# Cross-attention of a decoder on one core: the work of eight batches laid out as one stream of head slots

**Profile.** One profiled execution on the slowest core, in us unless ns is written; L12 is line 12 of the kernel. 1 busy time (PEld: TensorE's weight loads), 2 busy tenths in 40 slices (PEclk: granted clock), 3 DMA queues, 4 the chain that ended last, 5 costly groups with the idle time before them and its releaser, 6 DMA issues.

```text
span 877.0 us, 16800 instructions
## 1 busy us (share of the span) xinstructions
PE 663.1 (76%) x4797; PEld 510.8 (58%) x4798; DVE 495.0 (56%) x1716; ACT 331.7 (38%) x801; POOL 254.7 (29%) x312
## 2 busy tenths in 40 slices
PE   4888964788888886998987876737703999999950
PEld 2566642566566563665775644416503999999940
DVE  3688854666666663454776367777602444444428
ACT  1344433355555543563221566634200333223310
POOL 4212121232222213231003013352375233322334
PEclk9999986799999997899999999977555999999985
DMA  9300002222222211940000000008522122212226
GB/s 281 75 1 1 0 1 86 85 86 87 73 79 76 76 43 49 342 122 0 1 1 0 1 1 2 1 1 281 190 102 84 57 61 64 66 56 66 61 89 202
DMA packets 64403, 64.69 MB, mean 74 GB/s; under 512 B 11912, under 2 KB 58715, under 8 KB 64349
## 3 DMA queue, kind: packets, MB, share of 16 engines
q1 hardware_dynamic: 59884, 55.41, 20.8%
q0 software_dynamic: 4464, 8.63, 2.8%
HBM read 34.76 MB, written 18.17 MB: 60 GB/s over the span
## 4 chain that ended last, share of the span: by engine, by line
PE 32%; issue 10%; DVE 9%; POOL 8%; DMA 1%; ACT 1%; POOLq 1%; DVEq 1%; SPq 0%; ACTq 0%
PE bank L2052 9%; PE bank L2063 9%; POOL slots L2251 3%; POOL work L1837 3%; DVE work L1760 2%; PE bank L1226 2%; PE bank L1592 2%; PE bank L1234 1%; PE bank L2043 1%; PE bank L1217 1%; PE bank L284 1%; DVE work L2225 1%; POOL work L260 1%; PE bank L1242 1%; POOLq L2313 1%
## 5 line engine op out<-in xcount | busy, mean ns | idle before, releaser
L260 POOL TENSOR_TENSOR work<-work,minus_half 128x2 f32<-128x2 f32 x48 | 34.3, 717 | 206.9 <-DVE work L229 206.7
L2102 ACT ACTIVATE work<-bank,early 128x128 f32<-128x128 f32 x180 | 51.5, 368 | 112.1 <-PE bank L2052 112.1
L2052 PE MATMUL bank<-early 128*128 128x128 f32 x720 | 90.4, 280 | 1.1 <-DVE early L2204 1.1
L2263 POOL DMA_INDIRECT results<-work x45 | 52.8, 1173 | 119.8 <-DVE work L2215 119.1
L2052 PEld LDWEIGHTS bank<-early 128*128 128x128 f32 x720 | 86.6, 197 | 1.5 <-DVE early L2204 1.5
L2063 PE MATMUL bank<-work 128*128 x360 | 85.3, 379 | 0.0
L1041 ACT ACTIVATE work<-bank 128x384 f32<-128x384 f32 x128 | 59.8, 492 | 40.9 <-PE bank L941 39.8
L284 PE MATMUL bank<-ident,work 128*128 128x128 f32 x256 | 43.5, 298 | 40.1 <-DVEq L2313 17.8
L2063 PEld LDWEIGHTS bank<-work 128*128 128x128 f32 x360 | 64.8, 190 | 7.5
L284 PEld LDWEIGHTS bank<-ident,work 128*128 128x128 f32 x256 | 31.9, 152 | 50.6 <-DVEq L2313 19.0
L241 DVE TENSOR_SCALAR work<-x,work 128x256 f32<-128x256 f32 (+1 forms) x96 | 43.0, 490 | 28.8 <-POOL work L260 28.5
(11 more groups left out here) (320 smaller groups left out, 1570.5 us busy)
## 6 DMA issues: line engine op xcount, KB each, us to landing
work<-work SPq DMA_DIRECT2D x192, 64.0 KB, 2.6
work<-in_L_ffn_w SPq DMA_DIRECT2D x2, 3584.0 KB, 24.9
slots<-work SPq DMA_DIRECT2D x1, 5805.0 KB, 34.1
early<-slots SPq DMA_DIRECT2D x45, 129.0 KB, 2.1
work<-in_L_ffn_w SPq DMA_DIRECT2D x1, 5120.0 KB, 16.5
work<-results SPq DMA_DIRECT2D x16, 256.0 KB, 5.3
early<-in_ctx_T SPq DMA_DIRECT2D x2, 1024.0 KB, 11.3
work<-in_ctx_T SPq DMA_DIRECT2D x8, 256.0 KB, 2.8
```

The source lines that it names most:

```text
L260: pool.tensor_tensor(self.rstd[:, par], self.var[:, par], self.c.minus_half[:, 0:NT], ALU.pow).then_inc(self.s_rstd, 1)
L2052: ins = pe.matmul(b_h[par][:, f * P:(f + 1) * P], b_.w1s[:, par, n, f * P:(f + 1) * P], b_.xsT[:, par, n, :], start=(n == 0), stop=(n == N ...
L2102: ins = act.activation(b_.hT[:, par, f, :], banks[2 + par][:, f * P:(f + 1) * P], ACT.Gelu, bias=b_.b1T[:, bass.ds(e, 1), f])
L2263: pool.indirect_dma_start(ys, bass.IndirectOffsetOnAxis(ap=b_.dest[:, par], axis=0), b_.res[:, par], None, bounds_check=2 * N_TOK - 1, oob ...
```

**Timings so far.**

| what | value |
|---|---|
| median of 3 runs | 881.55 us (878.09 to 884.1) |
| the profiled execution's own time | 878.71 us |
| its span | 877.0 us |
| TensorE matmul busy | 663.1 us (76%) |
| TensorE weight load busy | 510.8 us (58%) |
| VectorE busy | 495.0 us (56%) |
| ScalarE busy | 331.7 us (38%) |
| GpSimd busy | 254.7 us (29%) |
| mean granted TensorE clock | 0.905 of full speed |
| first matmul of the cross-attention | at 124.47 us |
| first matmul for row maxima | at 145.30 us |
| first matmul of the stage after it | at 346.11 us |

**Task.**

```python
x = x + _L0_attn_ref(_layernorm(x), ...)
x = x + _L0_xattn_ref(_layernorm(x), ctx, ctx, wq, wk, wv)       # this stage
...                                                              # four more stages

def _L0_xattn_ref(q, k, v, wq, wk, wv):
    qh, kh, vh = (proj(q, wq), proj(k, wk), proj(v, wv))         # (8, 16 heads, 256, 16)
    scores = einsum('bhqd,bhkd->bhqk', qh, kh) * scale
    scores = where(tril(ones((s, s))), scores, 0.0)
    attn = softmax(scores, axis=-1)
    out = einsum('bhqk,bhkd->bhqd', attn, vh)
```

**Modification.** Every engine now runs one loop over slots, 16 for each batch, fully unrolled. Slot n of batch b holds head n of that batch's exponentials and head n+6 (of one batch further on) of the maxima, which lead by 22 slots; all the other phases sit at fixed slots among them: on TensorE the suffix in slot 1, the last values of the batch before in slot 2, v of the next batch in slot 3, the output turned over in slot 4, k of batch b+3 in slot 5, values in 6, 10 and 14, x of b+3 turned over in slot 8, the maxima transposed in slot 11 and q of b+3 in slot 13. The projections, x and the suffix, which used banks A, B and C, all use bank A now; `values` and `turn_o` keep B and C. `q6` and `k6` have three buffers instead of two, with semaphores of their own, and `mx` has two instead of one. The context for v is read from the copy that is already in SBUF, so its own load (`ctxv`) is gone. The 24 DMAs for stacking stay, still on SyncE.

```diff
+    LEAD = H + 6
+    RING = 3
+    FIRST, LAST = -3 * H, NB * H + 7
-    ctxv = c.take([P, 2, NC, S])
-    q6, k6 = c.take([P, 2, H, S], BF16), c.take([P, 2, H, S], BF16)
+    q6, k6 = c.take([P, RING, H, S], BF16), c.take([P, RING, H, S], BF16)
-    mx = c.take([P, NT, H])
+    mx = c.take([P, 2, NT, H])
+    def slots():
+        for at in range(FIRST, LAST):
+            yield at, at // H, at % H
+    def present(b):
+        return 0 <= b < NB
...
     def sync(sp):
-        over_batches(sp, [(1, load_ctx), (0, stack)], depth=4)
+        for b in range(NB):
             sp.wait_ge(s_qp, b + 1)
             sp.wait_ge(s_kp, b + 1)
+            wait(sp, s_st, (b - RING + 1) * H)
...
     def tensor(pe):
-        over_batches(pe, [(2, turn_m), (2, project_v), (0, project_k), (0, turn_x), (0, project_q), (2, suffix),
-                          (3, turn_o), (1, first), (2, both)], depth=4)
+        for at, b, n in slots():
+            if 0 <= at + LEAD < NB * H:
+                scores((at + LEAD) // H, (at + LEAD) % H)
+            if present(b):
+                scores_T(b, n)
+            if n == 1 and present(b):
+                suffix(b)
+            if n == 2 and present(b - 1):
+                values(b - 1, 3)
+            if n == 3 and present(b + 1):
+                project_v(b + 1)
+            if n == 4 and present(b - 1):
+                turn_o(b - 1)
+            if n == 5 and present(b + 3):
+                project_k(b + 3)
+            if n in (6, 10, 14) and present(b):
+                values(b, n // 4 - 1)
+            if n == 8 and present(b + 3):
+                turn_x(b + 3)
+            if n == 11 and present(b + 1):
+                turn_m(b + 1)
+            if n == 13 and present(b + 3):
+                project_q(b + 3)
...
     def scalar(act):
-        over_batches(act, [(2, copy_m), (2, copy_v), (0, split_k), (0, copy_x), (0, split_q), (2, exps)], depth=4)
+        for at, b, n in slots():
+            if present(b):
+                exps(b, n)
+            if n == 0 and present(b + 2):
+                part_2(b + 2, qr, qp, s_qr, s_q2)
+            if n == 1 and b < 0:
+                ones_under_k(b + RING)
+            if n == 2 and present(b - 1):
+                copy_o(b - 1, 1)
+            if n == 4 and present(b + 1):
+                copy_v(b + 1)
+            if n == 6 and present(b + 3):
+                part_1(b + 3, kp, s_k, s_k1)
+            if n == 8 and present(b + 3):
+                part_2(b + 3, kr, kp, s_kr, s_k2)
+            if n == 9 and present(b + 3):
+                copy_x(b + 3)
+            if n == 11 and present(b):
+                copy_o(b, 0)
+            if n == 12 and present(b + 1):
+                copy_m(b + 1)
+            if n == 14 and present(b + 3):
+                part_1(b + 3, qp, s_q, s_q1)
...
     def vector(dve):
-        over_batches(dve, [(0, norm), (1, rest_k), (1, rest_q), (3, take_suffix), (4, take_on), (2, maxima)], depth=6,
-                     before_last=norm_ahead(c, dve, x, (s_xT, NB), (s_add, AHEAD)))
+        for at, b, n in slots():
+            if 0 <= at + LEAD < NB * H:
+                maximum((at + LEAD) // H, (at + LEAD) % H)
+            if n == 2 and present(b):
+                take_suffix(b)
+            if n == 3 and present(b + 3):
+                wait_x(dve, w, b + 3)
+                statistics(b + 3, (b + 3) % 2)
+            if n == 4 and b == NB:
+                norm_ahead(c, dve, x, (s_xT, NB), (s_add, AHEAD))()
+            if n == 5 and present(b - 1):
+                take_on(b - 1)
+            if n == 6 and present(b + 3):
+                normalise(b + 3, (b + 3) % 2)
+            if n == 7 and present(b + 3):
+                rest(b + 3, kp, kr, s_k1, s_kp, s_kr)
+            if n == 9 and present(b + 1):
+                split_maxima(b + 1)
+            if n == 15 and present(b + 3):
+                rest(b + 3, qp, qr, s_q1, s_qp, s_qr)
...
     def gpsimd(pool):
-        over_batches(pool, [(0, norm), (3, send_m), (1, part_k), (1, part_q), (4, add_y)], depth=6, before_last=norm_ahead(c, pool, x))
+        for at, b, n in slots():
+            if n == 1 and present(b + 2):
+                part_3(b + 2, qr, qp, s_q2, s_qp)
+            if n == 4 and present(b + 3):
+                norm(b + 3, (b + 3) % 2)
...
+            if n == 6 and present(b - 1):
+                add_y(b - 1)
+            if n == 9 and present(b + 3):
+                part_3(b + 3, kr, kp, s_k2, s_kp)
+            if n == 12 and present(b + 1):
+                send_m(b + 1)
```

More of the change, by code:

```diff
@@ L139, in __init__ @@
         self.stage_sems, self.given = None, []
+        self.lasting = {n: ctx.enter_context(nc.semaphore(n))
+                        for n in ("ca_m_landed", "moe_weights", "moe_pad", "moe_pads_stored")}
         self.next_norm = None
@@ L801, in cross_attention @@
     s_qp, s_kp = sem("qp"), sem("kp")
-    s_half = [sem("half0"), sem("half1")]
+    s_half = [[sem(f"half{half}_{ring}") for ring in range(RING)] for half in range(2)]
     s_sc = sem("scores")
@@ L822, in cross_attention, with stacked @@
     s_add = sem("add")
-    def sync(sp):
[L825 to L831, removed]
+    def slots():
+        for at in range(FIRST, LAST):
+            yield at, at // H, at % H
+    def stacked(b):
+        return 16 * N_DMA * (b // RING + 1)
+    def present(b):
+        return 0 <= b < NB
+    def sync(sp):
+        for b in range(NB):
             sp.wait_ge(s_qp, b + 1)
             sp.wait_ge(s_kp, b + 1)
+            wait(sp, s_st, (b - RING + 1) * H)
             for half in range(2):
-                wait(sp, s_st, b * H - 2 * H + (half + 1) * H // 2)
-                c.alone(sp)
-                wait(sp, s_half[half], 16 * N_DMA * b)
                 rows_of = slice(half * P // 2, (half + 1) * P // 2)
@@ L840, in stack, with turn_m @@
                     for r, k in enumerate(part):
-                        sp.dma_start(dst[r * HD:(r + 1) * HD, par, half * H // 2:(half + 1) * H // 2, :],
-                                     src[rows_of, par, k, :]).then_inc(s_half[half], 16)
-        over_batches(sp, [(1, load_ctx), (0, stack)], depth=4)
+                        sp.dma_start(dst[r * HD:(r + 1) * HD, b % RING, half * H // 2:(half + 1) * H // 2, :],
+                                     src[rows_of, b % 2, k, :]).then_inc(s_half[half][b % RING], 16)
     def tensor(pe):
         wait_weights(pe, w, "ca")
-        def turn_m(b, par):
+        def turn_m(b):
             pe.wait_ge(s_mp, b + 1)
-            wait(pe, s_later, b)
-            pe.wait_ge(s_kr, at_most(b + 2, NB))
-            c.alone(pe)
+            pe.wait_ge(s_xnT, min(b + 3, NB))
+            pe.wait_ge(s_v32, b + 1)
             for t in range(NT):
@@ L857, in turn_m, with project_v @@
             ins.then_inc(s_mT, 1)
[L859 to L862, removed]
+        def project_v(b):
+            wait(pe, s_later, b)
+            pe.wait_ge(s_qr, min(b + 2, NB))
             for t in range(NT):
                 for n in range(NC):
-                    ins = pe.matmul(bank_b[:, t * D:(t + 1) * D], ctxv[:, par, n, t * P:(t + 1) * P], w.cv[:, n, :],
-                                    start=(n == 0), stop=(n == NC - 1))
+                    ins = pe.matmul(bank_a[:, t * D:(t + 1) * D], c.ctxT[:, n, b * S + t * P:b * S + (t + 1) * P],
+                                    w.cv[:, n, :], start=(n == 0), stop=(n == NC - 1))
@@ L879, in turn_x @@
[L879 to L885, removed]
+                    ins = pe.matmul(bank_a[:, m * S:(m + 1) * S], w.ck[:, n, m * P:(m + 1) * P],
+                                    c.ctxT[:, n, b * S:(b + 1) * S], start=(n == 0), stop=(n == NC - 1))
+            ins.then_inc(s_k, 1)
+        def turn_x(b):
+            pe.wait_ge(ln.s_xn, b + 1)
+            pe.wait_ge(s_kr, b + 1)
+            turn_over(pe, ident, ln.xn[:, b % 2], bank_a, s_xT)
@@ L886, in suffix, with project_q @@
+        def project_q(b):
+            pe.wait_ge(s_xnT, b + 1)
+            wait(pe, s_mrow, b - 1)
+            for m in range(NC):
+                for n in range(NC):
+                    ins = pe.matmul(bank_a[:, m * S:(m + 1) * S], w.cq[:, n, m * P:(m + 1) * P], xnT[:, n, :],
+                                    start=(n == 0), stop=(n == NC - 1))
+            ins.then_inc(s_q, 1)
+        def suffix(b):
             pe.wait_ge(s_v32, b + 1)
             pe.wait_ge(s_mrow, b + 1)
-            pe.wait_ge(s_kr, at_most(b + 3, NB))
+            pe.wait_ge(s_qr, min(b + 3, NB))
@@ L891, in suffix, with turn_o @@
                     ins = pe.matmul(bank_a[:, t * D:(t + 1) * D], c.after[:, :] if k == t else c.ones[:, :],
-                                    v32[:, par, k, :, 0:HD], start=(k == t), stop=(k == NT - 1))
+                                    v32[:, b % 2, k, :, 0:HD], start=(k == t), stop=(k == NT - 1))
             ins.then_inc(s_suf, 1)
[L895 to L905, removed]
+        def turn_o(b):
```

(73 more changed lines are left out.)

92 lines of the change are left out of this document (36 added, 56 removed).

**Effect.** New time over old: 1.0098, so slower.

| what | before | after |
|---|---|---|
| median of four runs | 880.55 us | 888.92 us |
| ratio of the two, 95% interval | | 1.0098 (1.0058 to 1.0137) |
| profiled execution: its own time | 878.71 us | 885.0 us |
| its span | 877.0 us | 883.3 us |
| mean granted TensorE clock | 0.905 | 0.892 |

The kernel got 1% slower. In the profiled executions the stage went from 221.64 to 227.64 us, and the stages behind it from 530.9 to 531.3 us, so 6.0 of the 6.3 us of the spans are the stage's. By part: the start, up to the first transposed score, went from 45.9 to 50.8 us; from the first to the last transposed score it went from 166.2 to 167.3 us; what follows took 9.5 us in both.

What follows compares the result with a forecast made beforehand. TensorE was taken to bound a batch step, with 3.45 us idle. Some seven steps gaining 18 us, about 1 us lost at the start and about 2 gained at the end give 19: 881.55 - 19 = 862.5 us, range 850 to 876.

Steps and rivals of the forecast that it cites:

- A step takes 21.4 us, 2.6 less than the mean of about 24: Middle of the stage: of TensorE's 3.45 us idle per batch, 1.2 us stays, as VectorE takes maxima while TensorE projects.
- x turned over has to wait for VectorE's rest of k, 0.69 us behind a maximum: In bank A: turning x waits for VectorE's rest of k, queued 0.69 us behind a maximum; a wait that stays.
- Over some seven steps: Middle of the stage: the gain per step, counted over some seven steps, gives 18 us.
- The six uses of bank A form one chain: Projections, x and suffix: copies between bank A's uses stand behind queued heads; part of the 1.2 us left per batch.
- The stacking is near its limit: 24 DMAs take 15.86 us to issue; some 11 us estimated from a split q to the first score needing it.
- The start has about 1 us more: Start of the stage: about 1 us lost, with first batches through one bank and first stacking still before the first scores.
- The end was to gain about 2 us: End of the stage, where batches have no projections left: a gain of about 2 us.
- The rival that I gave: One late link stops all heads behind it: 0.3 us more in each of 16 slots, step 26.2 us, kernel about 895.
- within 1%: Whole kernel: the case of a time within 1% of the kernel before, chance 0.11.
- slower: Whole kernel: the case of a slower kernel, chance 0.08.

**Why the prediction was wrong.**

The prediction was 862.5 us, 850 to 876, and the kernel took 888.92. The main cause of the outcome: the new schedule puts VectorE's normalisation of x in the same slot as GpSimd's addition of the output, just ahead of the two VectorE instructions (a maximum and the subtraction for k) that must be done before TensorE turns x over. The two normalising instructions take 1.88 us instead of 0.73, TensorE stands idle for 1.85 to 2.01 us in four of the five batches that have an x to turn, and after three of these four gaps its granted clock falls to 1.2 GHz for 3.4 us. So the idle time moved to another place instead of going away. With the normalisation two slots earlier and nothing else changed, a full batch took 21.92 us instead of 23.5 and the kernel 881.06 us, a ratio to the kernel before of 1.0012 (0.998 to 1.0045) where the change as made has 1.0098 (1.0058 to 1.0137). That is the loss. That nothing was gained has two more causes, the start and the end of the stage, below.

The points one by one.

- "A step takes 21.4 us, 2.6 less than the mean of about 24." This is the step that failed. It left 1.2 us of idle TensorE for all waits, on the ground that mixing spreads them, and put nothing on what one engine's work does to another's in the same slot. As built a full batch was 23.5 us in the mean, a gain of 0.5. Without the collision it was 21.92, with 1.8 us of idle TensorE, so the estimate of the mixed schedule itself was 0.5 off. I had named the right place ("x turned over has to wait for VectorE's rest of k, 0.69 us behind a maximum"), but I took the normalisation's duration from a schedule in which it never ran beside these additions; only maxima did. The columns of slots for VectorE and GpSimd, put side by side, show the normalisation and the additions both at slot 6. The Trainium skill ("SBUF — State Buffer", section "Who interferes with whom") says that VectorE and GpSimd share a pair of SBUF ports, and that when a VectorE instruction runs in a mode that uses both of its port pairs, as a `tensor_scalar` or a cast can, whichever of the two engines issues first holds the shared pair for its whole instruction. The trace agrees in its times: the normalising instruction that met the 1.27 us addition ended 0.15 us after it, and with the addition moved away the pair took 0.73 us. Which mode the instruction ran in no run shows. Not all of VectorE's work suffers: the maxima, which read PSUM, took 0.42 us at most in the changed kernel, beside GpSimd's additions too.
- "Over some seven steps." Only five batches have projections, and only there a step took about 24 us before; the last two of the seven steps took 19.3 us each and had no such gain to give. With the normalisation earlier, the five steps gained 9.0 us together, and 18 were in the sum.
- The clock was left out of the sum; I took it as full, as in the step before. The changed kernel has four stretches of 3.4 us at half the clock between 175 and 345 us, each behind a gap of about 2 us. Their price can be read in the changed kernel itself: of four batches with the lengthened normalisation, the three with a stretch took 24.04 to 24.26 us and the one without 22.94. So a stretch costs 1.1 to 1.3 us, and the collision with the wait behind it about 1.0 us more than the 21.92 us with the earlier normalisation.
- "The six uses of bank A form one chain." At the full clock this chain cost the middle almost nothing: x in a bank of its own moved a batch from 22.94 to 22.82 us with the late normalisation, and from 21.92 to 21.80 us with the early one. But it was through this bank that TensorE came to wait long enough for its clock to fall. With x in its own bank and the normalisation left where it was, the half-clock stretches of the middle were gone as well, and the stage took 221.0 us instead of 227.6 (kernel 1.0044, 1.0008 to 1.008). So the loss in the middle needs both, VectorE's lateness and TensorE's wait for it through the bank, and either remedy takes most of it away.
- "The stacking is near its limit." In the middle it held: 15.27 us of issues fit, and TensorE waited only once for it after 176 us, 0.8 us, in the last batches.
- "The start has about 1 us more." It had 4.9 (45.9 to 50.8 us), of which 3.2 lie before the first matmul for row maxima and 1.7 behind it. With x in its own bank 1.2 came back, but only 0.2 when the normalisation was earlier too. The clock is not the cause: TensorE was at half the clock for 35.7 us of the start instead of 27.3, but with the earlier normalisation for only 23.6 us, and the start still took 50.2. What remains I read from the schedule and did not test: the projections of the first batches go through one bank, and 22 heads of maxima now stand before the first exponential instead of 16.
- The end was to gain about 2 us. This had the wrong sign: from the first transposed score of batch 5 to the next stage it took 55.9 us before and 59.8 after. In the last three batches there are no projections, so the slots are short, and the chain of split, transpose, copy and DMA, which starts in slot 9 and must have landed by slot 0, shows: 2.2 and 2.1 us of idle TensorE. Leaving these two waits out, on top of the earlier normalisation, shortened this end to 54.6 us and the stage from 220.8 to 214.6, and brought the ratio from 1.0012 to 0.9922 (0.9892 to 0.9952). Beside the collision, this is the largest part of the missing gain that a run accounts for.

The rival that I gave (one late link in the order stops all heads behind it, 895 us) came true in its mechanism in part: one late link, at bank A, but as one gap a batch and not as 0.3 us in each of 16 slots, and late for a reason that I had not named. The ratio of 1.0098 lies just inside the case "within 1%", which had 0.11; slower had 0.08.

In sum, for the stage of the profiled executions: 4.9 us were lost at the start and 1.2 between the first and the last transposed score, where 19 were to be won in all. With the earlier normalisation and without the two waits at the end, the stage was 7.1 us shorter than before. The 12 us that are still missing to the forecast lie in the five full steps (2.6), in the start (3.6) and from the first transposed score of batch 5 on (5.9), where two more full steps and the 2 us of the end had been counted. No run tested these last parts. The stages behind, which are the same in all kernels, took between 530.9 and 538.8 us from one profiled execution to the next, so differences of a few microseconds between kernels are read in the stage and not in one total.

**What to carry to other kernels.**

When work of several engines is laid out in common slots, read each slot across all engines, not only along each one: a GpSimd addition lengthened VectorE's normalisation and its casts in the same slot (1.88 us instead of 0.73, 1.30 instead of 0.25), though not its maxima, and this costs most where a third engine stands in order behind them. Moving the colliding work is no cure in itself; it must go where nobody waits (the same addition moved to slot 10 made the kernel 0.8% slower still, and the normalisation moved to slot 4 gained 0.9%). When a gain is taken per step, count the steps that really have the work: here five, not seven. A schedule tuned for the full batches has to be read again for the first and last ones, whose short slots no longer cover the latency of a DMA that is fixed a number of slots ahead.

**What the hardware showed that I had not expected.**

- In the changed kernel, gaps of about 2 us in an otherwise busy TensorE were enough to bring the granted clock from full to half for 3.4 us, though not every time: behind those of 2.01, 1.85, 1.86 and 2.19 us it fell, behind one of 1.86 us (ended at 259.3 us) and one of 2.10 us (ended at 331.9 us) it stayed full. With gaps of 0.85 us before x is turned, in the kernel with the earlier normalisation, it stayed full from 178 to 325 us.
- VectorE's tiny casts lose as much time as long instructions: two of 128 x 16 elements took 1.30 us instead of 0.25 beside a GpSimd addition of 1.26 us.
- A float32 matmul of 128 x 256 shows as two loads and two matmuls here: seven of them came to fourteen loads of 2.89 us in all, about 0.41 us for each of the seven.
